# Reordering the second half of the projections, a first routing group of 8 tiles, and 13 tiles summed on VectorE

### What is the reference?

```python
# attention-like layer: x is (8, 2048, 1024) float32
k = einsum('bsd,ed->bse', x, Wk);  v = einsum('bsd,ed->bse', x, Wv)
r = sigmoid(einsum('bsd,ed->bse', x, Wr))
decay = exp(-exp(time_decay));  eu = exp(time_first);  kv = k * v
# scan over the sequence:  wkv = state + eu * kv_t;  state = decay * state + kv_t
x = layernorm(x + einsum('bsd,ed->bse', r * wkv, Wo))
# mixture of 8 experts, the best 2 of each token
w = softmax(einsum('bsd,ed->bse', x, W_router) + b_router)
w = w where it is one of the token's two largest, else 0
e = einsum('bsd,eod->bseo', x, W_experts) + b_experts
x = layernorm(x + einsum('bseo,bse->bso', e, w))
```

### What was edited?

It differs in the following from the kernel above.

- Units: the first two blocks of each of chunks 0 to 2 go chunk by chunk, the rest as before; their weight blocks are loaded ahead of the inputs of chunks 1 and 2. In the second half, chunk 3 runs four blocks ahead of chunk 4.
- TensorE starts with 30 matmuls on a constant tile, whose result nobody reads.
- The first routing group has 8 tiles (10 before). The first 9 expert tiles need only it (13 before). The expert segments are now cut at tiles 8, 13 and 16, so that tiles 0 to 12 need the first 33 expert tiles alone.
- The output projections of tiles 8 to 11, the routing of group 0 and its tables lie between the units of the second half; four output projections are left behind the last unit (six before).
- The one-hot planes are made in fewer operations on bf16 operands.
- GpSimd issues three gathers ahead of the last four expert pieces; there are four gather buffers (three before).
- In the expert loop the work of group 1 comes some tiles earlier. 13 tiles (8 before) get their bias there and are summed on VectorE; three (8 before) are summed on TensorE, the part that needs no expert result first.

```diff
@@ -16,26 +16,33 @@
 DC = 8
 NE = 8
 TT = 16
-TA = 10
-ND = 8
+TA = 8
+TC = 13
+ND = TC
 CHUNKS = ((0, 4), (4, 3), (7, 3), (10, 3), (13, 3))
-FIRST = [(c, ec) for ec in range(DC) for c in range(3)]
-SECOND = [(c, ec) for ec in range(DC) for c in (3, 4)]
+PAIR = 2
+LEAD = 4
+FIRST = [(c, ec) for c in range(3) for ec in range(PAIR)] + [(c, ec) for ec in range(PAIR, DC) for c in range(3)]
+SECOND = ([(3, ec) for ec in range(LEAD)]
+          + [(c, ec - LEAD if c == 4 else ec) for ec in range(LEAD, DC) for c in (4, 3)]
+          + [(4, ec) for ec in range(DC - LEAD, DC)])
 UNITS = FIRST + SECOND
 NF = len(FIRST)
 NU = len(UNITS)
-MIX = ((0,), (1, 2), (3,), (4, 5), (6,), (7, 8), (9,))
+MIX = ((0,), (1, 2), (3,), (4, 5), (6,), (7,))
 TB = TT - TA
-EARLY = 13
+EARLY = 9
 NT = 39
-ATILES = 27
+ATILES = 23
+CTILES = 33
 HI = ((0, ATILES), (EARLY, NT - EARLY))
-NG = 3
+NG = 4
 NX = 2
-OMB = (0, 1, 2, 0, 2, 1)
...
@@ -288,6 +294,9 @@
                 xpiece(0, i, d_x0[i])
             wblock(0, 1)
             wblock(0, 2)
+            for ec in range(1, PAIR):
+                for kind in range(3):
+                    wblock(ec, kind)
...
@@ -316,15 +325,18 @@
             g.wait_ge(pe_r, NF)
             expert(2)
             expert(3)
-            for ec in range(7):
-                g.wait_ge(pe_r, NF + 2 * ec + 2)
+            for ec in range(4):
+                g.wait_ge(pe_r, UNITS.index((4, ec)) + 1)
                 behind(ec)
-            g.wait_ge(pe_r, NU - 1)
+            g.wait_ge(pe_r, UNITS.index((3, 7)) + 1)
             expert(7, range(4))
-            g.wait_ge(pe_r, NU)
-            behind(7)
+            for ec in range(4, 8):
+                g.wait_ge(pe_r, UNITS.index((4, ec)) + 1)
+                behind(ec)
+            for j in range(NG - 1):
+                gather(j)
             expert(7, range(4, 8))
-            for j in range(NG + 2):
+            for j in range(NG - 1, NG + 2):
                 gather(j)
             for j in range(NT):
                 scatter(j)
@@ -335,9 +347,9 @@
                     g.dma_start(out=bexb[:], in_=bex[:, :]).then_inc(d_bex, 16)
             for i in range(3):
                 g.wait_ge(d_ys[i], 16 * len(range(i, NT, 3)))
-            for i in range(TA, TT):
-                g.dma_start(out=W[i - TA][:, 0:2048].rearrange("p (k o) -> p k o", k=2),
-                            in_=rows(i)).then_inc(d_gt[i - TA], 16)
+            for i in range(TC, TT):
+                g.dma_start(out=W[i - TC][:, 0:2048].rearrange("p (k o) -> p k o", k=2),
+                            in_=rows(i)).then_inc(d_gt[i - TC], 16)
...
@@ -502,30 +519,32 @@
 
             def total(i):
 
-                t.wait_ge(dg_done, i - ND + 1)
                 t.wait_ge(gT_ev, 2)
-                if i == ND:
+                if i == TC:
                     t.wait_ge(xsT_ev, NT)
-                elif i < ND + 3:
-                    t.wait_ge(yb_ev, NT - 2 + i - ND)
                 else:
-                    t.wait_ge(o_done, i - 2)
-                ps = pr[TOB[(i - ND) % 3]]
+                    t.wait_ge(yb_ev, NT - 2 + i - TC)
+                ps = pr[TOB[i - TC]]
                 for h in range(2):
                     hs = slice(h * 512, (h + 1) * 512)
                     t.matmul(ps[:, hs], ident[:], X1[:, i * 1024 + h * 512:i * 1024 + (h + 1) * 512],
                              start=True, stop=False)
                     t.matmul(ps[:, hs], gT[:, i % 8 * 128:(i % 8 + 1) * 128], bexb[:, hs], start=False, stop=False)
+
+            def finish(i):
+
+                ps = pr[TOB[i - TC]]
+                t.wait_ge(dg_done, i - TC + 1)
+                t.wait_ge(d_gt[i - TC], 16)
                 for k in range(2):
-                    if i < TA:
-                        t.wait_ge(d_gb[i % 3], 16 * (i // 3 + 1))
-                    elif k == 0:
-                        t.wait_ge(d_gt[i - TA], 16)
                     for h in range(2):
                         hs = slice(h * 512, (h + 1) * 512)
                         ins = t.matmul(ps[:, hs], dcol_of(i, k), gplace(i, k)[:, hs], start=False, stop=(k == 1))
                 ins.then_inc(pe_sum, 1)
 
+            t.wait_ge(warm_done, 1)
+            for _ in range(WARM):
...
@@ -541,31 +560,46 @@
                         ort(i - 2)
                 if len(tiles) == 1:
                     unit(u, (1, 2))
+            unit(NF + 7, (0,))
+            otr(6)
+            unit(NF + 7, (1,))
+            ort(6)
+            unit(NF + 7, (2,))
             unit(NF + 8, (0,))
+            otr(7)
+            omm(8)
+            ort(7)
+            unit(NF + 8, (1, 2))
+            unit(NF + 9)
+            unit(NF + 10, (0,))
             otr(8)
-            unit(NF + 8, (1, 2))
+            omm(9)
             ort(8)
-            unit(NF + 9, (0,))
-            otr(9)
-            unit(NF + 9, (1,))
-            ort(9)
-            unit(NF + 9, (2,))
-            unit(NF + 10)
+            unit(NF + 10, (1,))
+            rank(0)
+            unit(NF + 10, (2,))
             unit(NF + 11)
             unit(NF + 12, (0,))
-            rank(0)
-            unit(NF + 12, (1, 2))
-            for u in range(NF + 13, NU):
-                unit(u)
+            otr(9)
+            unit(NF + 12, (1,))
+            ort(9)
+            unit(NF + 12, (2,))
+            unit(NF + 13, (0,))
             omm(10)
+            unit(NF + 13, (1, 2))
+            unit(NF + 14, (0,))
             omm(11)
+            unit(NF + 14, (1, 2))
+            unit(NF + 15, (0,))
             otr(10)
+            unit(NF + 15, (1,))
+            ort(10)
+            inverse(0)
+            unit(NF + 15, (2,))
             omm(12)
-            ort(10)
             otr(11)
+            ort(11)
             omm(13)
-            ort(11)
-            inverse(0)
             otr(12)
             omm(14)
             ort(12)
@@ -585,16 +619,20 @@
                     otr(15)
                 if j == 2:
                     ort(15)
-                if j == 4:
+                if j == 3:
                     rank(1)
-                if j == 8:
+                if j == 6:
                     inverse(1)
-                if j in (11, 20):
-                    gtr((j - 11) // 9)
-                if 12 <= j < 12 + ND:
-                    bias(j - 12)
-            for i in range(ND, TT):
+                if j in (8, 17):
+                    gtr((j - 8) // 9)
+                if 9 <= j < 17:
+                    bias(j - 9)
+                if 18 <= j < 18 + TC - 8:
+                    bias(j - 10)
+            for i in range(TC, TT):
                 total(i)
...
+                own = bass.AP(rf, grp * TA, [[2 * TT, 128], [TT, 2], [1, nt]])
+
+                def plane(k):
+                    return bass.AP(mix, planes + k * nh, [[wide, 128], [2 * nh, n], [1, nh]])
+
+                step(ts(hif[:, 0:n].rearrange("p (k t) -> p k t", k=2), own, -127.0 / 256, ALU.add, MAGIC, ALU.add))
+                step(ts(hi[:, 0:n], hif[:, 0:n], -MAGIC, ALU.add))
+                step(tt(lo[:, 0:n].rearrange("p (k t) -> p k t", k=2), own,
+                        hi[:, 0:n].rearrange("p (k t) -> p k t", k=2), ALU.subtract))
+                step(tt(plane(0), bass.AP(hi, 0, [[2 * TB, 128], [1, n], [0, nh]]),
+                        bass.AP(jidx, h0, [[NT + 1, 128], [0, n], [1, nh]]), ALU.is_equal))
+                tt(mix[:, 0:planes].rearrange("p (n c) -> p n c", c=128),
+                   bass.AP(lo, 0, [[2 * TB, 128], [1, n], [0, 128]]),
+                   bass.AP(klo, 0, [[128, 128], [0, n], [1, 128]]), ALU.is_equal)
+                step(tt(bass.AP(mix, planes + nh, [[wide, 128], [nt * 2 * nh, 2], [2 * nh, nt], [1, nh]]),
+                        bass.AP(mix, planes, [[wide, 128], [nt * 2 * nh, 2], [2 * nh, nt], [1, nh]]),
+                        bass.AP(tk128, grp * TA, [[2 * TT, 128], [TT, 2], [1, nt], [0, nh]]), ALU.mult))
+                ts(plane(0), plane(0), pcol[:, 0:1], ALU.mult).then_inc(oneh_done, 1)
...
+                    v.wait_ge(d_out[{3: 0, 5: 1, 7: 2, 9: 3, 11: 5}[i]], 16)
                 if i == 0:
                     v.wait_ge(bia_done, ND)
...
@@ -896,47 +949,52 @@
                 unit(NF + 1 + k)
                 for i in tiles[1:]:
                     norm(i)
+            unit(NF + 7)
+            norm(8)
             unit(NF + 8)
-            unit(NF + 9)
             v.wait_ge(pe_rt, TA)
             top2(0, (0,))
+            unit(NF + 9)
+            top2(0, (1,))
+            norm(9)
             unit(NF + 10)
-            top2(0, (1,))
+            ranks(0)
+            slots(0, (0,))
             unit(NF + 11)
+            slots(0, (1,))
             unit(NF + 12)
-            ranks(0)
-            for u in range(NF + 13, NU):
-                unit(u)
-            slots(0)
+            offsets(0)
             norm(10)
+            unit(NF + 13)
             onehots(0)
             norm(11)
+            unit(NF + 14)
+            unit(NF + 15)
```

(145 more changed lines are left out.)

186 lines of the change are left out of this document (77 added, 109 removed).

### Where does the old version spend its time?

How to read it: one execution, slowest core, us unless ns; L and a number is a source line. 1 busy time by engine, 2 the same in 40 slices (tenths; PEclk the granted TensorE clock), 3 DMA queues, 4 the chain that set the end, 5 groups by cost and what they waited for, 6 DMA issues and landing times.

```text
span 498.4 us, 8905 instructions; the slowest of 8 cores (483.4 to 498.4 us)
## 1 busy us (share of the span) xinstructions
PE 431.8 (87%) x2503; PEld 220.4 (44%) x2542; DVE 255.2 (51%) x514; ACT 241.9 (49%) x390; POOL 143.9 (29%) x208
## 2 busy tenths in 40 slices
PE   0689999999999999989473899999999999679493
PEld 0145555555555555545231455554445554333121
DVE  0246776666686777687826424422230009656333
ACT  1235444455366656644223474454335557565545
POOL 8980000000611011115002135544444544501300
PEclk9999999999999999999776999999999999988657
DMA  7999999980799996758944234433333479996874
GB/s 96 157 171 170 161 160 165 188 132 0 129 192 224 218 244 180 162 93 118 160 145 126 86 107 129 128 128 128 114 120 117 138 163 262 211 199 246 287 281 168
DMA packets 33979, 79.79 MB, mean 160 GB/s; under 512 B 4616, under 2 KB 6664, under 8 KB 33936
## 3 DMA queue, kind: packets, MB, share of 16 engines
q0 software_dynamic: 23872, 53.00, 56.2%
q1 hardware_dynamic: 10064, 26.23, 15.2%
HBM read 85.80 MB, written 22.81 MB: 218 GB/s over the span
## 4 chain that ended last, share of the span: by engine, by line
PE 70%; DMA 12%; DVE 6%; ACT 4%; issue 4%; POOL 2%; DVEq 0%; ACTq 0%; POOLq 0%
PE psP L361 29%; PE pr L465 24%; PE psY L383 7%; DMA xg<-x_d,gi 5%; DMA W<-xh 4%; PE psX L442 3%; PE pr L383 2%; PE pr L526 2%; PE psT L396 1%; DMA W<-y_d 1%; POOL W L248 1%; DMA y_d<-yb,ri 1%; DVE xr L616 1%; DVE mix L616 1%; PE pr L518 1%
## 5 line engine op out<-in xcount | busy, mean ns | idle before, releaser
L361 PE MATMUL psP<-W 128*128 128x384 bf16 (+1 forms) x953 | 172.3, 340 | 18.0 <-DMA W<-wp 12.1
L465 PE MATMUL pr<-W,xsT 128*128 x605 | 142.2, 386 | 5.9 <-issue 2.5
L361 PEld LDWEIGHTS psP<-W 128*128 128x128 bf16 x960 | 92.8, 98 | 92.3 <-issue 23.5
L465 PEld LDWEIGHTS pr<-W,xsT 128*128 128x128 bf16 x624 | 60.2, 99 | 76.1 <-issue 14.8
L257 POOL DMA_DIRECT2D W<-we x64 | 34.3, 668 | 175.5 <-PE psP L361 175.4
L1008 ACT CAST yb<-pr 128x1024 bf16<-128x1024 f32 x39 | 39.4, 1011 | 76.2 <-PE pr L465 63.2
L281 POOL DMA_INDIRECT y_d<-yb,ri x39 | 40.7, 1043 | 91.5 <-ACT yb L1008 81.8
L974 ACT ACTIVATE th<-psP 128x384 f32<-128x384 f32 (+1 forms) x40 | 20.4, 511 | 87.8 <-PE psP L361 83.9
L275 POOL DMA_INDIRECT xg<-x_d,gi x39 | 38.1, 976 | 53.3 <-issue 39.0
L1002 ACT COPY xsT<-psX 128x1024 bf16<-128x1024 bf16 x39 | 39.6, 1016 | 4.8 <-PE psX L442 4.7
L616 DVE TENSOR_TENSOR X<-th,kv 128x384 bf16<-128x384 f32 (+1 forms) x40 | 23.4, 586 | 24.9 <-ACT th L977 23.2
(11 more groups left out here) (170 smaller groups left out, 416.9 us busy)
## 6 DMA issues: line engine op xcount, KB each, us to landing
W<-we POOLq DMA_DIRECT2D x64, 256.0 KB, 16.3
xr<-xt SPq DMA_DIRECT2D x16, 512.0 KB, 8.2
W<-wp POOLq DMA_DIRECT2D x24, 256.0 KB, 29.8
x_d<-X SPq DMA_DIRECT2D x16, 256.0 KB, 9.8
out<-W SPq DMA_DIRECT2D x8, 512.0 KB, 2.7
gb<-y_d SPq DMA_DIRECT2D x7, 512.0 KB
W<-xh POOLq DMA_DIRECT2D x16, 192.0 KB, 36.4
out<-z SPq DMA_DIRECT2D x6, 512.0 KB, 6.0
```

Source lines behind the costliest of these rows:

```text
L361: ins = t.matmul(psP[n % 4][:, 0:CHUNKS[c][1] * 128], wcol(ec, kind, dc), xcol(c, dc), start=(dc == 0), stop=(dc == DC - 1))
L465: ins = t.matmul(ps[:, h * 512:(h + 1) * 512], xsT[j % NX][:, dc * 128:(dc + 1) * 128], W[dc][:, bass.ds(col + 512 if h else col, 512)], s ...
```

### What were the times without the change?

| | before |
|---|---|
| time, median of 3 runs | 499.39 us (497.7 to 520.16) |
| profiled execution, its own time | 500.24 us |
| span of its slowest core (core 6) | 498.4 us |
| spans of all eight cores | 483.4 to 498.4 us |
| busy, share of that span: TensorE, VectorE, ScalarE, GpSimd | 87%, 51%, 49%, 29% |
| first and last matmul of the expert loop | 284.6 and 458.5 us |
| mean granted clock of TensorE, core 6 | 0.941 |

### What was predicted before the run?

It took TensorE's waits before the expert loop, the loop and the tail as bounds: start 17 us earlier, 3 and 5 us added, some 2 back, loop end near 447, plus a 30 us tail: 477 us, 8 in 10 between 467 and 488.

### What happened to the run time?

The edit saved 1.2% of the run time.

| | before | after |
|---|---|---|
| time, median of 10 runs | 502.27 us (497.7 to 520.16) | 495.01 us (492.75 to 536.96) |
| profiled execution, span of the slowest core | 498.4 us (core 6) | 490.9 us (core 0) |
| last projection unit ends | 232.8 us | 243.2 us |
| expert loop, first and last matmul | 284.6 to 458.5 us | 270.6 to 449.4 us |
| from the loop's end to the end | 39.9 us | 41.5 us |

The ratio of the times is 0.9882, 95% interval 0.9841 to 0.9924.

What follows compares the result with a forecast made beforehand.

Steps and rivals of the forecast that it cites:

- The last projection unit at about 242 us: End of the projections: some 9 us later, from 7 us of projections, about 5 of VectorE work, less 3 at the start.
- Expert tile 0 near 267 instead of 284.5 us: Start of the expert loop: four projections and late expert pieces, about 25 us, follow the last unit; 17 us saved.
- the late expert pieces: Between last projection unit and expert loop: counted with the four remaining output projections as about 25 us together.
- 3 us for the expert biases of five more tiles: In the expert loop: five more bias pairs add 3 us.
- 5 us for a stall at tile 9: In the expert loop: group 1's tables come after tile 6, so tile 9's gather and scatters queued behind are late; 5 us.
- 2 us back: At the expert loop's end: a fourth gather buffer takes back some 2 us.
- loop end near 447: End of the expert loop: near 447 us instead of 458.5, after the earlier start, added biases, stall and fourth gather buffer.
- A tail of 30 us instead of 40: Behind the expert loop: three TensorE tiles remain instead of eight, first sums done ahead; 30 us, 10 saved.
- reach past the loop: Behind the expert loop: five more VectorE combines of over 4 us each, and loads waiting for stores, within the 30 us.
- The strongest way to the other side: Group 1's late tables stall the loop some 12 us around tile 9, earlier interleaving stalls TensorE as much; about 496 us.

### Why was the prediction right about the loop and wrong about the end?

I had forecast 477 us (467 to 488); the kernel takes 495.0 us, and its ratio to the kernel before is 0.9882. The direction was right, the size was more than three times too large (22 us of 499 forecast, 1.2% or some 6 us measured).

- **The last projection unit at about 242 us.** It ended at 243.2 us. The weight blocks loaded earlier and the warmed clock together brought the first output projection forward from 130.7 to 128.3 us, 2.4 us where I had said 3. The last unit ended 10.4 us later than before; with 7.2 us for the two output projections moved ahead of it and those 2.4 us, some 5.6 us are left for the routing among the units, where I had said 5.
- **Expert tile 0 near 267 instead of 284.5 us.** It began at 270.6 us: 14 us saved of 17. Part of the 14 is a change of core, since the slowest core before (core 6) began its loop later than the seven others: the medians over all eight cores are 281.0 us before and 270.4 us after, 10.6 us. I had put "the late expert pieces", the last parts of the expert weights, into a lump of 25 us. They were a limit of their own: GpSimd issues the last four behind three gathers, and those behind a wait for the group's table. In a run of the unedited changed kernel a piece was under way from 258.15 to 271.69 us and the loop began at 272.99, its first tile at a slow 6.47 us. With only the order of the two changed, the loop began at 268.21 us and the first tile took 3.71; over all cores the median start moved from 273.0 to 268.8 us. The kernel's time was then 495.9 us beside 497.7 on the same chip, a difference that the runs don't resolve.
- **In the expert loop, 3 us for the expert biases of five more tiles, 5 us for a stall at tile 9, which waits for the second group's table, 2 us back: loop end near 447.** It ended at 449.4 us. The stall is there, 2.5 us of idle and a tile at 5.30 instead of 3.45 us. The loop took 178.8 us against 174 of before, 5 us more where 6 were forecast. This step was right in its sum; no run separates the 2 us of the fourth gather buffer.
- **A tail of 30 us instead of 40: this is the step that failed.** It took 41.5 us. I had counted three tiles on TensorE instead of eight, and named the sums and loads that "reach past the loop" without adding them up. Seven of the thirteen sums still stood behind 446 us, each about 4.7 us on VectorE, where TensorE had needed 3.85 us for a tile at a granted clock of 0.54. With the old tail put back into the changed kernel (8 tiles on VectorE, 8 on TensorE) it took 498.1 us, a ratio of 0.9854 to the kernel before on the same chip; the changed kernel itself has 0.9882, and 0.985 on another chip. So the new tail is worth nothing that these runs show, where I had forecast 10 us.

The strongest way to the other side that I had named gave about 496 us, near the 495.0 measured, but by a stall of some 12 us around tile 9. That stall was 4.4 us with its slow tile: the nearness of the number is luck.

**The main cause: from about 415 to 470 us the kernel is limited by its transfers, whose bytes the change left as they were (79.79 MB in all, before and after), with VectorE's longer row of sums close behind.** Loads, stores, gathers and scatters share the DMA engines, which are 0.9 busy from 430 to 460 us; a load of 512 KB took up to 21.57 us to land. With half the loads and stores of the 13 sums left out, and ScalarE's final normalizations of seven of these tiles placed a few expert tiles earlier in the loop, so that buffers come free sooner, the kernel took 484.2 us (ratio 0.9598, 0.9512 to 0.9683), and 28 to 32 us from the loop's last copy to the end, beside 39 to 44 us in the changed kernel on the same chip. With those early normalizations alone it took 495.7 us (0.9842), and with them and half of VectorE's work on the 13 sums left out 494.3 us (0.9828, 0.9729 to 0.9926): VectorE then waited 47 us for loads. Sums that could start earlier only moved the competition forward: with the early normalizations alone the DMA share from 400 to 430 us was 0.87, beside 0.73 in the unedited kernel, and the loop ended near 461 us instead of 455.6; with half of VectorE's work left out as well the share was 0.87 again, on the chip of the unedited kernel. This is shown on the early normalizations; half the transfers with the normalizations where the change has them was not tried.

VectorE's row is the second limit, close behind: half the stores left out alone, with the normalizations where the change has them, brought 495.7 us (0.9839); in that run the fourth sum still waited 14.5 us for the store of tile 0 and VectorE had hardly a gap from 450 us on. So neither edit alone shows the cause. What share of the 13.5 us (497.7 to 484.2) belongs to the loads, and what to the stores once the sums start early, was not tried.

By the Trainium skill, "DMA: Bandwidth & Descriptors", section "Measured" under "Bandwidth", two cores of one HBM domain that both stream get about 358 GB/s each. The 323 GB/s from 460 to 473 us at a DMA share of 0.94 lie not far below; but from 430 to 460 us the share was 0.90 at only 254 GB/s, so on this trace the busy share of the engines, not the rate in GB/s, tells that the transfers are full.

### What carries over to other kernels?

Before work is moved off TensorE at a kernel's end, add up what the other resources must still do there: the bytes left at the rate that the profile shows when the DMA share is near 0.9, and the other engine's row, number of pieces times its pace. When an edit that removes a visible wait (15 us here) brings nothing that the runs resolve, relieve two suspects on one common base, one in each run, instead of one after the other on the old base: only that told transfers (484 us) from VectorE (494 us). When two profiles are of different cores, compare the same stage over all cores before a difference is called a gain (14 us on the slowest cores here, 10.6 us on the median core). And a transfer that the next stage needs in full shouldn't stand in an issuing engine's queue behind a wait for something else.

### What did the runs show of the hardware that I had not expected?

- A transfer of 512 KB took 2.7 us when the queues had run dry (the last three output stores, median), 7.4 us as the median of nine loads of the sums, 11.7 us as that of the other four, and 21.57 us for the longest, amid gathers and scatters. No duration of a quiet stretch could be used for the busy one.
- A wait that the profile calls "issue" can be a wait for a transfer: ahead of expert tile 0 the row of TensorE read 4.92 us of "issue", a wait for nothing that the profile shows, while the chain showed a weight transfer of 13.55 us that ended 1.3 us before the tile.
- After that wait of 4.9 us the first expert tile took 6.47 instead of 3.71 us. The pause cost 2.8 us more than its own length, as the clock had fallen: from 273 to 279.5 us the granted clock was 0.55, near the lower of its two levels (1.2 and 2.4 GHz), and from 268 to 272 us it was 1.00 where the wait was gone.
